# Layer 3 of a four-layer decoder: the filmed attention's first norm, context, queries and search issued from within the self attention before it

## The chip, the core and the metric

One Trainium2 chip, of which the program uses one core. Its engines are TensorE (PE, matrix products; PEld is its weight load), VectorE (DVE), ScalarE (ACT), GpSimd (POOL) and SyncE (SP, which issues the transfers). Each engine runs its own instructions in order, and engines wait for each other through semaphores. The metric is device time in microseconds (us), lower is better.

## The reference, cut to what matters

A pre-norm decoder of four layers on x, 2 batches of 512 tokens of 128 features. Each layer is self attention, cross attention to a context of 77 rows of 96 features, and a feed-forward part. Layer 3's first two parts are those in question:

```python
x = x + _L3_attn_ref(_layernorm(x), ...)                  # 16 heads of 8, causal
h = _layernorm(x)
x = x + _L3_xattn_ref(h, ctx_768, ...)

def _L3_xattn_ref(x_text, x_vision, ...):                 # 4 heads of 32, K_TOP = 32
    Q = x_text @ Wq;  K = x_vision @ Wk
    scores = where(mask, einsum(Q, K) / sqrt(32), -inf)
    topv, topi = top_k(scores, 32);  probs = softmax(topv)
    attn_mean = (probs scattered to topi).mean(heads)
    c_t = (attn_mean @ (x_vision @ Wv)) * text_mask
    x = layernorm(x_text, g_norm_in, b_norm_in)           # a second norm, of the normed input
    x = x * (1 + gate * scale_in(c_t)) + gate * shift_in(c_t)
    y = s4d(x, ...)                                       # a convolution along the tokens, by a Fourier transform
    y = y * (1 + gate * scale_out(c_t)) + gate * shift_out(c_t)
    ...                                                   # a feed-forward and a last norm
```

## The kernel before, in words

Features lie on the 128 partitions and tokens on the free axis; a half (512 columns) is one batch. Everything is float32. Each stage is a class with one method for each engine (`tensor`, `scalar`, `vector`, `pool`); the main program calls them stage by stage, so the order of the calls in a method is the order of that engine's queue, written by hand. Eight PSUM banks (`c.bank[0]` to `[7]`, 128x512) hold what PE writes.

`LayerNorm` works on two halves. For each: `center` (PE, one product with a centring matrix), `square` (ACT), `take` (DVE copies the centred half), `deviate` (PE, four one-column products), `root` (ACT, square root), `invert` (DVE), `spread` (PE, four products that spread the reciprocal over a bank), `scale` (DVE). `prime` (L314) makes ACT load the square root's table.

`NarrowSelf` (l3a) goes through 8 quads of heads (four of each batch), each in three steps. PE forms scores in a ring of three banks (0 to 2, `ring`, L2197), DVE takes row maxima from them, PE turns the maxima, DVE subtracts them from the queries (`shift_queries`, L2468), PE forms shifted scores in banks 3 to 6 (`shifted`), ACT exponentiates them (`exps`, L2374), POOL cuts them to the causal part (L2424), and PE weighs the values (`weigh`, bank 7). For batch 1 the end is: `take_out` (ACT, L2382), `turn_sums`, `invert` (L2474 to L2482), `spread` (L2302), `divide` (L2492), `project` and `add` (L2499), which adds to x. In what follows shifted(6,2) is step 2 of quad 6.

`FilmedAttention` (l3x) then runs its norm (both halves), context projections, query projections (`Projections`, two of 512 columns) and a second norm of the same input (`rstd_in`, `spread_second_norm`). Then for each of 8 tiles t of 128 tokens: PE forms `score`s of 4 heads x 77 in bank t % 2 (from the third on after `exp_ready` of tile t - 2, which has read that bank), ACT copies them (L3392), DVE finds the largest 32 in four rounds of max and replace (`search`, L3520 and L3531), ACT exponentiates with the peaks of the first round (L3409), POOL masks (L3550, L3554), ACT sums (L3487) and scales (L3494), and PE averages the heads (`turn_average`, products of `scaled_h` with the scaled rows). Between them PE also forms the taps of the convolution in four quarters (`taps.tensor`, 32 products of 16 columns each), which ACT takes (L3089) and SP moves; after tile 3 come the context's weighing and the film.

Of the kernel before, what the change touches and what calls it, by code (L numbers as in the profile page):

```python
# [20 lines left out]
P = 128  # L21
# [424 lines left out]
class Projections:  # L446
# [3 lines left out]
    def __init__(self, c, jobs, follows=False, norm=None, early=0):  # L450

        self.c, self.jobs, self.follows, self.norm, self.early = c, jobs, follows, norm, early
        self.first = c.proj_count
        c.proj_count += len(jobs)
# [4 lines left out]
    def place(self, k, lhsT, rhs):  # L461
        return self.c.bank[4 + k % 4][0:lhsT.shape[1], 0:rhs.shape[1]]
# [1659 lines left out]
class NarrowSelf:  # L2122
# [13 lines left out]

    SLOTS = (0, 2, 1, 3)
# [7 lines left out]
    def __init__(self, c, ln, index, s):  # L2145
        self.c, self.ln, self.index, self.s = c, ln, index, s
        self.norm = ln.use(c.x, c.h, (c.x_ready, 2 * index + 2))
        self.q, self.q_slots = c.part(0, N), c.part(N, 4, S)
        self.k_spare = c.part(3072, 2, N)
        self.mask = c.part(5120, S)  # L2150
        self.out, self.expanded = c.part(5632, 2, S), c.part(6656, S)
        self.recips = c.part(7168, 16, 4)
        self.v = c.part(10240, NT, 384)
        self.peaks = [c.turned_probs[:, 0, :], c.turned_probs[:, 1, :], c.bent[:, 0, :]]
        self.scratch = c.part(7680, 4, S)
        self.filled = c.since("narrow_constants_filled")
# [12 lines left out]
        self.expanded_ready = c.since("narrow_recips_expanded")  # L2169
        self.places, self.taken = self.order()  # L2170

# [25 lines left out]
    def ring(self, key):  # L2197
        return self.c.bank[4 if key == ("end", B - 1) else self.places[key] % 3]
# [18 lines left out]
    def tensor(self, pe):  # L2217
# [129 lines left out]
    def scalar(self, act):  # L2347
# [84 lines left out]
    def vector(self, dve):  # L2432
# [665 lines left out]
class FilmedAttention:  # L3098
# [10 lines left out]
    def __init__(self, c, ln, index):  # L3109
# [8 lines left out]
        self.work = c.part(scratch, 2, 4 * L)  # L3118
        self.k_heads = c.part(scratch + 8 * L, 4, B * L)
# [17 lines left out]
        self.norm = ln.use(c.x, c.h, (c.x_ready, 2 * index + 2))  # L3137
# [9 lines left out]
        self.context = Projections(c, jobs)  # L3147
        jobs = []
        for i in range(2):
            jobs.append((self.q[:, 512 * i:512 * i + 512], c.par(s, "wq"), c.h[:, 512 * i:512 * i + 512], None,  # L3150
                         1.0))
        self.proj = Projections(c, jobs, follows=True, norm=ln.done(self.norm), early=1)
# [33 lines left out]
        self.film_const = c.sb("film_const", [P, 4])  # L3186

# [7 lines left out]
    def take_context(self, dve):  # L3195
        self.context.vector(dve)
# [3 lines left out]
    def spread_second_norm(self, pe):  # L3200

        c = self.c
        pe.wait_ge(self.rstd_in_ready, 1)
        for i in range(2):
            for g in range(TT):
                last = c.mm(c.bank[2 + i][:, g * P:(g + 1) * P], self.rstd_in[:, i, g:g + 1].broadcast_to([P, P]),
                            c.const("ident"))
            last.then_inc(self.rstd_in_spread, 1)
# [65 lines left out]
    def tensor(self, pe):  # L3274
        c = self.c
        self.ln.tensor(pe, self.norm, self.context.tensor)
        self.proj.tensor(pe)
        pe.wait_ge(self.k_ready, 4)
        pe.wait_ge(*self.proj.done())
        for t in range(NT):  # L3280
            b, bank = t // TT, c.bank[t % 2]
            if t >= 2:
                pe.wait_ge(self.exp_ready, t - 1)
            c.mm(bank[:, 0:4 * L].rearrange("p (h l) -> p h l", h=4), self.q[:, t * P:(t + 1) * P],
                 self.k_heads[:, :, b * L:(b + 1) * L], stop=False)

            c.mm(bank[:, 0:4 * L], c.ones_bf[:], c.key_mask[:, b, :], start=False).then_inc(self.scores_ready, 1)
            if t == 0:
                self.spread_second_norm(pe)
            if 1 <= t <= 4:  # L3290
                self.taps.tensor(pe, t - 1)
# [7 lines left out]
            if t >= 2:  # L3299
                self.turn_average(pe, t - 2)  # L3300
# [14 lines left out]
        ln, ffn, out, then = self.ln, self.norm_ffn, self.norm_out, self.then_norm  # L3315
# [78 lines left out]
    def scalar(self, act):  # L3394
        c = self.c
        self.ln.scalar(act, self.norm)
        for i in range(2):
            c.nc.scalar.activation(self.rstd_in[:, i, :], c.bank[2 + i][:, 0:4], ACT.Sqrt, bias=c.const("eps_squared"),
                                   scale=1.0 + EPS).then_inc(self.std_in_ready, 1)
        self.copy_scores(act, 0)  # L3400
        for t in range(NT):
# [12 lines left out]
            if t:  # L3414
                self.scale_by_sums(act, t - 1)
            if t + 1 < NT:
                self.copy_scores(act, t + 1)
            if t == 0:
                for i in range(2):
                    act.wait_ge(self.rstd_in_spread, i + 1)  # L3420
                    c.nc.scalar.copy(self.xn[:, i * S:(i + 1) * S], c.bank[2 + i][:, :]).then_inc(self.rstd_in_taken, 1)
            if 1 <= t <= 4:
# [7 lines left out]
        self.scale_by_sums(act, NT - 1)  # L3430
# [37 lines left out]
    def turn_average(self, pe, t):  # L3468
# [5 lines left out]
        if t == 0:  # L3474
            pe.wait_ge(self.rstd_in_taken, 2)
# [5 lines left out]
    def scale_by_sums(self, act, t):  # L3481
# [6 lines left out]
        last.then_inc(self.summed, 1)  # L3488
        act.wait_ge(self.inverted, t + 1)
# [8 lines left out]
    def search(self, dve, t):  # L3498
# [35 lines left out]
        last.then_inc(self.selected, 1)  # L3534
# [70 lines left out]
    def vector(self, dve):  # L3605
        c, v = self.c, self.c.nc.vector
        self.ln.vector(dve, self.norm, self.take_context)
        self.proj.vector(dve)
        dve.wait_ge(self.std_in_ready, 2)
        v.reciprocal(self.rstd_in, self.rstd_in).then_inc(self.rstd_in_ready, 1)  # L3610
        self.fill_film_const(dve)
        for t in range(NT):
            self.search(dve, t)
# [4 lines left out]
        ln, ffn, out, then = self.ln, self.norm_ffn, self.norm_out, self.then_norm  # L3618
# [63 lines left out]
def decoder_kernel(nc, inputs, out):  # L3682

    with ExitStack() as ctx:
# [13 lines left out]
        l3x = FilmedAttention(c, ln, 10)  # L3698
# [30 lines left out]
        def _(pe):  # L3729
# [9 lines left out]
            l3a.tensor(pe)  # L3739
# [4 lines left out]
        def _(act):  # L3744
# [10 lines left out]
            l3a.scalar(act)  # L3755
# [17 lines left out]
        def _(dve):  # L3773
# [11 lines left out]
            l3a.vector(dve)  # L3785
# [128 lines left out]
```

## Time and profile before

| | |
|---|---|
| median of 3 runs | 1359.5 us (1355.67 to 1361.33) |
| the profiled execution's own time | 1355.04 us |
| its span, first to last instruction | 1353.2 us |
| busy share: PE, DVE, ACT, POOL | 94%, 52%, 40%, 19% |
| mean granted TensorE clock | 0.953 |

Busy PE is not PE at its peak, as its clock is 1.2 or 2.4 GHz (0.5 or 1.0 in the rows) and the ends of matmuls are modelled. A float32 product appears as two matmul records in the trace. L212 is the helper that issues all matmuls; tiles of large buffers appear as `arena`.

### The profile page before, as it was taken

The numbers are of one execution on the slowest core, as the hardware profiler recorded it, in microseconds if no ns is written. First come the engines' busy times: TensorE is split into PE (matmuls) and PEld (weight loads), VectorE is DVE, ScalarE is ACT, GpSimd is POOL, SyncE is SP. The second block draws the span as 40 slices with busy tenths as digits, with TensorE's granted clock in tenths as the row PEclk, the third lists the DMA queues.
The fourth block names the chain that finished last, engine by engine and source line by source line (L and its number), as shares of the span: only waits on it lengthen the run. The fifth ranks groups of instructions, "written<-read, shape, count | busy, mean of one in ns | idle before, by whom it ended". The sixth has DMA issues, their size and how long they took to land.

```text
span 1353.2 us, 19034 instructions
## 1 busy us (share of the span) xinstructions
PE 1276.9 (94%) x7006; PEld 703.1 (52%) x7006; DVE 698.7 (52%) x1913; ACT 535.8 (40%) x1234; POOL 259.0 (19%) x338
## 2 busy tenths in 40 slices
PE   7999999968999999999999989999999899999999
PEld 4764444446744444546546644344555467644443
DVE  5744333334555533477577654633567478235433
ACT  3355122224325322236336426433435536344233
POOL 0116000050101300000000201499723423000000
PEclk9999999969969999999999989999979977999999
DMA  7000100000000100100000000010110001000100
GB/s 287 1 1 4 62 29 24 17 34 2 2 1 0 34 33 17 47 1 2 1 1 2 1 1 1 0 63 16 53 73 1 1 1 56 1 0 0 47 31 16
DMA packets 8266, 32.65 MB, mean 24 GB/s; under 512 B 1296, under 2 KB 2416, under 8 KB 7536
## 3 DMA queue, kind: packets, MB, share of 16 engines
q1 hardware_dynamic: 8176, 31.46, 6.4%
q8 instruction: 56, 0.92, 0.3%
q14 instruction: 34, 0.28, 0.1%
HBM read 30.67 MB, written 0.52 MB: 23 GB/s over the span
## 4 chain that ended last, share of the span: by engine, by line
PE 89%; DVE 6%; ACT 3%; issue 1%; POOL 1%; DMA 0%; POOLq 0%; SPq 0%; DVEq 0%; ACTq 0%
PE bank L212 82%; PE bank L666 3%; DVE arena L1281 1%; PE bank L1878 1%; PE bank L693 1%; DVE arena L2049 1%; PE bank L855 0%; ACT ln_squares L319 0%; PE bank L1144 0%; PE bank L2256 0%; DMA early_params<-in_params_l0a 0%; DVE ln_centered L344 0%; ACT hidden L2374 0%; PE bank L1910 0%; DVE arena L491 0%
## 5 line engine op out<-in xcount | busy, mean ns | idle before, releaser
L2895 DVE TENSOR_TENSOR arena<-arena,bank 128x512 f32<-128x512 f32 (+1 forms) x240 | 160.5, 684 | 285.8 <-PE bank L212 167.2
L212 PE MATMUL bank<-arena 128*32 128x16 f32 (+14 forms) x1972 | 249.5, 416 | 24.7 <-DVE arena L2049 5.2
L212 PE MATMUL bank<-h,expert_weights 128*128 128x512 f32 (+1 forms) x536 | 264.9, 597 | 1.2 <-ACT arena L2773 1.2
L212 PE MATMUL bank<-arena,expert_weights 128*128 128x512 f32 (+1 forms) x480 | 237.8, 593 | 0.4 <-DVE arena L2895 0.4
L212 PEld LDWEIGHTS bank<-arena 32*128 32x128 f32 (+5 forms) x1972 | 143.9, 193 | 92.0 <-issue 30.7
L212 PEld LDWEIGHTS bank<-h,expert_weights 128*128 128x128 f32 (+1 forms) x536 | 99.8, 189 | 124.6 <-issue 117.3
L212 PEld LDWEIGHTS bank<-arena,expert_weights 128*128 128x128 f32 (+1 forms) x480 | 90.9, 190 | 109.1 <-issue 94.1
L2773 ACT ACTIVATE arena<-bank 128x512 f32<-128x512 f32 (+1 forms) x112 | 66.8, 596 | 198.1 <-PE bank L212 198.1
L212 PE MATMUL bank<-scaled_h,expert_weights 128*128 128x512 f32 x168 | 85.8, 592 | 0.0
L2773 ACT ACTIVATE arena<-bank,params_l3f 128x512 f32<-128x512 f32 x64 | 43.4, 687 | 77.4 <-PE bank L212 77.3
L2773 ACT ACTIVATE arena<-bank,params_l2f 128x512 f32<-128x512 f32 x64 | 43.4, 687 | 68.7 <-PE bank L212 68.6
L744 POOL COPY arena<-l2a_recips 128x512 f32<-128x512 f32 x16 | 9.8, 613 | 300.2 <-DVE l2a_recips L775 300.2
L2458 DVE CUSTOM_DVE_ANT_0 arena<-bank,arena 128x128 f32<-128x128 f32 (+3 forms) x128 | 56.4, 488 | 21.0 <-PE bank L212 20.6
L727 ACT ACTIVATE probs<-probs,peaks 128x128 f32<-128x128 f32 (+2 forms) x64 | 35.3, 552 | 80.4 <-DVE peaks L766 80.4
L2790 POOL TENSOR_TENSOR arena<-arena 128x512 f32<-128x512 f32 (+1 forms) x28 | 36.1, 1296 | 97.9 <-ACT arena L2779 97.9
L212 PE MATMUL bank<-arena,early_params 128*128 128x128 f32 (+2 forms) x250 | 49.3, 351 | 4.1 <-DVE arena L784 2.0
L212 PEld LDWEIGHTS bank<-scaled_h,expert_weights 128*128 128x128 f32 x168 | 31.2, 186 | 40.9 <-issue 39.8
L212 PE MATMUL bank<-h,early_params 128*128 128x512 f32 x96 | 44.1, 610 | 0.8 <-DVE x L799 0.8
L727 ACT ACTIVATE hidden<-hidden,peaks 128x128 f32<-128x128 f32 (+2 forms) x64 | 35.3, 552 | 19.8 <-DVE peaks L766 19.8
L212 PEld LDWEIGHTS bank<-arena,early_params 128*128 128x128 f32 (+1 forms) x250 | 32.0, 191 | 16.1 <-issue 9.3
L766 DVE CUSTOM_DVE_ANT_0 probs<-bank,arena 128x128 f32<-128x128 f32 (+2 forms) x64 | 28.2, 488 | 22.8 <-PE bank L212 22.8
L319 ACT ACTIVATE ln_squares<-bank 128x512 f32<-128x512 f32 x28 | 16.7, 596 | 55.6 <-PE bank L212 55.6
(366 smaller groups left out, 1847.7 us busy)
## 6 DMA issues: line engine op xcount, KB each, us to landing
expert_weights<-in_l0f_experts SPq DMA_DIRECT2D x8, 768.0 KB, 4.6
expert_weights<-in_l1f_experts SPq DMA_DIRECT2D x8, 544.0 KB, 3.6
expert_weights<-in_l2f_experts SPq DMA_DIRECT2D x8, 512.0 KB, 3.5
early_params<-in_dft SPq DMA_DIRECT2D x2, 2048.0 KB, 10.4
expert_weights<-in_l3f_experts SPq DMA_DIRECT2D x8, 512.0 KB, 3.8
early_params<-in_params_l2a SPq DMA_DIRECT2D x1, 2061.5 KB, 10.7
params_l3x<-in_params_l3x SPq DMA_DIRECT2D x1, 1288.5 KB, 13.5
early_params<-in_params_l0x SPq DMA_DIRECT2D x1, 1024.5 KB, 7.0
```

The lines of the kernel that those rows point to most:

```text
L212: return self.nc.tensor.matmul(out, lhsT, rhs, start=start, stop=stop, skip_group_check=True)
L319: c.nc.scalar.activation(self.squares[0:r, i * k:(i + 1) * k], c.bank[u["banks"][i]][0:r, 0:k], ACT.Square).then_inc(self.squares_ready, 1)
L666: last = c.nc.tensor.transpose(c.bank[3 + side][:, i * P:(i + 1) * P], self.probs(2 * k + side)[:, i * P:(i + 1) * P], c.const("ident"))
L693: last = c.nc.tensor.transpose(c.bank[7][:, qt * P:(qt + 1) * P], self.expanded[:, qt * P:(qt + 1) * P], c.const("ident"))
L727: last = c.nc.scalar.activation(values, values, ACT.Exp, bias=c.peaks[:, peak:peak + 1], scale=-1.0, accum_out=c.totals[:, total:total + 1])
L766: last = c.nc.vector.tensor_tensor_reduce(self.probs(2 * k + side)[:, at:at + n], c.bank[(2 * k + side) % 3][:, at:at + n], self.mask[:, S ...
L1281: v.tensor_reduce(self.peaks[:, n % 2, at:at + 3 * (P + 1) + 1:P + 1], self.ring(key)[:, 0:4 * K].rearrange("p (u k) -> p u k", u=4), AX.X ...
L1878: last = c.nc.tensor.transpose(self.ring(("turn", n))[:, t * P:(t + 1) * P], self.peaks[:, b, t, j * P:(j + 1) * P], c.const("ident"))
L2458: last = v.tensor_tensor_reduce(self.scratch[:, self.places[key] % 4, at:at + width], self.ring(key)[:, at:at + width], self.mask[:, S - w ...
L2773: c.nc.scalar.activation(self.slot(k), c.bank[2 + k % self.banks][0:w, :], func, bias=bias, scale=1.0).then_inc(self.bent_ready, 1)
L2790: self.c.nc.gpsimd.tensor_tensor(self.slot(k), self.slot(k), self.linear[0:w, k % 3, :], ALU.mult).then_inc(self.product_ready, 1)
L2895: v.tensor_tensor(self.slot(k), self.slot(k), other, ALU.mult).then_inc(self.hidden_ready, 1)
```

## The change

The filmed attention's work on the first batch is issued by the self attention's methods, which now get the next stage as `then`. Its place in each queue:

- PE: `center` of the first half behind turn of the last maxima in quad 6, the context products behind shifted(6,2), `deviate` behind weigh(6,1); after the last weigh `spread`, then between the last steps of the self attention the query projection of batch 0 and the scores of tiles 0 and 1. The self attention's `project` of batch 1 comes last.
- ACT: `square` ahead of the last exponentials of quad 6; behind the last exponentials the root table and the roots of both norms, then `take_out`, a load of the exponential's table, and the copy of the first scores.
- DVE: context copies, centred copy and film constants around the sums of quad 6; then the reciprocals, the scaled half, the query copy, and the searches of tiles 0 and 1. The self attention's `add` of batch 1 stands behind the second of the four rounds of search 0.

The second batch's norm and queries are issued in `FilmedAttention`, between the scores, the taps and the averages of the first. Banks are given by hand (`at`, `ring_end`, `last`), two buffers move within the arena, the second norm's reciprocal is split into halves, and `scale_by_sums` into `sum_probs` and `divide_by_sums`. The arithmetic is the same.

```diff
@@ class Projections
+        bank, column = self.at[k - self.first] if self.at else (4 + k % 4, 0)
@@ class NarrowSelf, tensor
             turn_peaks(n + 1)
+            if n == 6:
+                then.ln.center(pe, then.norm, 0)
...
             shifted(n, 2)
+            if n == 6:
+                self.wait_taken(pe, ("turn", self.QUADS - 1))
+                then.context.tensor(pe)
...
             if n == 6:
+                pe.wait_ge(*then.context.done())
+                then.ln.deviate(pe, then.norm, 0)
                 turn_sums(1, 0)
         weigh(self.QUADS - 1, 2)
+        then.ln.spread(pe, then.norm, 0)
         turn_sums(1, 1)
+        then.proj[0].tensor(pe)
         spread(1)
+        then.score(pe, 0)
+        then.score(pe, 1)
         project(1)
@@ class NarrowSelf, scalar
+            if n == 6:
+                then.ln.square(act, then.norm, 0)
             exps(n, 2)
+        then.ln.prime()
+        then.roots(act, 0)
         take_out(self.QUADS - 1)
+        c.act_then(act, c.nc.scalar.activation(then.table_primer[:], c.const("eps"), ACT.Exp))
+        then.copy_scores(act, 0)
@@ class NarrowSelf, vector
             if n == 6:
+                then.take_context(dve)
+                then.ln.take(dve, then.norm, 0)
                 invert(1, 0)
+                then.fill_film_const(dve)
+        then.invert_norms(dve, 0)
+        then.ln.scale(dve, then.norm, 0)
         invert(1, 1)
+        then.proj[0].vector(dve)
         divide(1)
-        add(1)
+        then.search(dve, 0, {1: lambda: add(1)})
+        then.search(dve, 1)
@@ class FilmedAttention
+    def score(self, pe, t):
+        c, b, bank = self.c, t // TT, self.c.bank[t % 2]
+        if t == 0:
+            pe.wait_ge(self.k_ready, 4)
+        if t % TT == 0:
+            pe.wait_ge(*self.proj[b].done())
+        if t >= 2:
+            pe.wait_ge(self.exp_ready, t - 1)
...
@@ class FilmedAttention, tensor
-        self.ln.tensor(pe, self.norm, self.context.tensor)
-        self.proj.tensor(pe)
...
+        self.spread_second_norm(pe, 0)
+        self.score(pe, 2)
+        self.score(pe, 3)
+        ln.center(pe, norm, 1)
+        self.taps.tensor(pe, 0)
+        ln.deviate(pe, norm, 1)
+        self.taps.tensor(pe, 1)
+        ln.spread(pe, norm, 1)
+        self.spread_second_norm(pe, 1)
+        self.turn_average(pe, 0)
+        self.proj[1].tensor(pe)
+        self.turn_average(pe, 1)
+        for t in range(TT, NT):
+            self.score(pe, t)
+            if t == 4:
+                self.taps.tensor(pe, 2)
+                self.taps.tensor(pe, 3)
...
-            if t >= 2:
-                self.turn_average(pe, t - 2)
+            self.turn_average(pe, t - 2)
@@ class FilmedAttention, scalar
+            if t == 1:
+                self.copy_scores(act, 2)
+                self.sum_probs(act, 0)
+                self.ln.square(act, self.norm, 1)
+                self.ln.prime()
+                self.roots(act, 1)
+                self.take_second_norm(act, 0)
+                self.divide_by_sums(act, 0)
...
@@ class FilmedAttention, vector
-        self.ln.vector(dve, self.norm, self.take_context)
-        self.proj.vector(dve)
...
+        ln.take(dve, norm, 1)
+        self.invert_norms(dve, 1)
+        self.search(dve, 2, {1: lambda: ln.scale(dve, norm, 1)})
+        self.proj[1].vector(dve)
+        for t in range(3, NT):
             self.search(dve, t)
```

## Rows read from the trace of the kernel before

**Rows 1.** The page's chain that ended last, shares of the span by engine.
```profile
PE 89%; DVE 6%; ACT 3%; issue 1%; POOL 1%; DMA 0%; POOLq 0%; SPq 0%; DVEq 0%; ACTq 0%
```

**Rows 2.** The chain in order of time: start us, us, what.
```profile
1078.55 0.68 PE bank L212 x8
...
1098.49 34.24 PE bank L212 x322
```

**Rows 3.** Window of PE's long run: us, busy (instructions) by engine, PEclk, DMA, GB/s.
```profile
1098.50:1132.70 34.20, 34.20 (x322) 28.45 (x322) 30.46 (x260) 21.56 (x98) 13.26 (x14) 0.70 0.01 2
```

**Rows 4.** Windows of 4 us, columns as in rows 3.
```profile
1084.00:1088.00 4.00, 4.00 (x5) 1.51 (x6) 0.69 (x1) 0.46 (x1) 0.00 (x0) 0.50 0.01 4
...
1108.00:1112.00 4.00, 4.00 (x60) 3.85 (x60) 3.82 (x33) 2.72 (x16) 2.21 (x3) 0.50 0.00 0
...
1116.00:1120.00 4.00, 4.00 (x63) 4.00 (x62) 3.83 (x34) 3.79 (x19) 1.85 (x2) 0.91 0.02 4
```

**Rows 5.** Timeline, last quads and the self attention's end: start us, us, engine, line, operation.
```profile
1066.36 0.71 PE L212 MATMUL bank<-arena 32*128 32x256 f32 x8
1067.09 1.21 ACT L2374 ACTIVATE probs<-bank 128x256 f32<-128x256 f32 x4 [1.01 <-PE bank L212]
1068.35 1.07 PE L212 MATMUL bank<-hidden,arena 128*32 128x384 f32 x16 [1.28 <-POOL hidden L2424]
1069.93 1.14 PE L212 MATMUL bank<-arena 32*128 32x512 f32 x8
1076.11 1.21 ACT L2374 ACTIVATE hidden<-bank 128x256 f32<-128x256 f32 x4 [0.99 <-PE bank L212]
1079.86 1.28 ACT L314 ACT_TABLE_LOAD   x1
1079.95 0.83 DVE L2474 SCALAR_TENSOR_TENSOR arena<-arena,consts 128x512 f32<-128x512 f32 x1 [9.25 <-ACT arena L2382]
1081.79 1.09 PE L2302 MATMUL bank<-consts,arena 128*128 128x128 f32 x4 [1.18 <-DVE arena L2482]
1082.92 0.69 DVE L2492 TENSOR_TENSOR arena<-arena,bank 128x512 f32<-128x512 f32 x1 [1.27 <-PE bank L2302]
```

**Rows 6.** Timeline of the filmed attention's norm, context and queries.
```profile
1088.78 0.43 PE L212 MATMUL bank<-context,params_l3x 96*128 96x154 f32 x2
1088.98 0.60 ACT L319 ACTIVATE ln_squares<-bank 128x512 f32<-128x512 f32 x1 [0.85 <-PE bank L212]
1089.48 1.84 PE L212 MATMUL bank<-consts,ln_squares 128*128 128x1 f32 x16
1092.12 3.59 PE L212 MATMUL bank<-consts,ln_rstd 128*128 128x128 f32 x16 [0.80 <-DVE ln_rstd L351]
1095.55 2.07 PE L212 MATMUL bank<-h,params_l3x 128*128 128x512 f32 x4
```

**Rows 7.** Timeline of PE beside the searches: second norm's spread, score, taps, average.
```profile
1099.42 2.05 PE L212 MATMUL bank<-consts,peaks 128*128 128x128 f32 x16
...
1114.23 1.24 PE L212 MATMUL bank<-arena 128*128 128x308 f32 x2
1115.76 4.37 PE L212 MATMUL bank<-arena 128*32 128x16 f32 x64
1120.06 1.99 PE L212 MATMUL bank<-scaled_h,arena 128*77 128x128 f32 x8
```

**Rows 8.** Timeline, the first two searches' first rounds and the second exponentials.
```profile
1099.97 0.66 DVE L3520 MAX8 totals<-arena 128x8 f32<-128x77 f32 x4 [0.91 <-ACT arena L3392]
...
1105.68 0.67 DVE L3520 MAX8 totals<-arena 128x8 f32<-128x77 f32 x4
...
1106.62 0.97 ACT L3409 ACTIVATE probs<-bank,peaks 128x77 f32<-128x77 f32 x4
```

**Rows 9.** Timeline: the last scaling on ACT, and the last averages on PE.
```profile
1154.03 1.11 ACT L3494 ACTIVATE arena<-probs,peaks 128x77 f32<-128x77 f32 x4 [0.31 <-DVE peaks L3540]
...
1158.44 1.91 PE L212 MATMUL bank<-scaled_h,arena 128*77 128x128 f32 x16
```

More of the change, by code:

```diff
@@ L461, in place @@
     def place(self, k, lhsT, rhs):
-        return self.c.bank[4 + k % 4][0:lhsT.shape[1], 0:rhs.shape[1]]
+        bank, column = self.at[k - self.first] if self.at else (4 + k % 4, 0)
+        return self.c.bank[bank][0:lhsT.shape[1], column:column + rhs.shape[1]]
     def tensor(self, pe):
@@ L2170, in __init__ @@
         self.places, self.taken = self.order()
+        self.ring_end = [self.places[key] % 3 for key in (("c", self.QUADS - 1, 3), ("turn", self.QUADS - 1))]
     def order(self):
@@ L2197, in ring @@
     def ring(self, key):
-        return self.c.bank[4 if key == ("end", B - 1) else self.places[key] % 3]
+        last = {("sums", B - 1, 1): 3, ("spread", B - 1): 5, ("end", B - 1): 4}
+        return self.c.bank[last[key] if key in last else self.places[key] % 3]
     def probs(self, g):
@@ L2215, in wait_taken, with tensor @@
         engine.wait_ge(*self.ring_taken.at(self.taken[self.places[key]]))
[L2217 removed]
+    def tensor(self, pe, then):
         c, s = self.c, self.s
@@ L3107, with __init__ @@
     K_TOP = 32
-    def __init__(self, c, ln, index):
+    def __init__(self, c, ln, index, before):
         self.c, self.ln, self.index, s = c, ln, index, "l3x"
@@ L3117, in __init__ @@
         scratch = n1 + 4736 + 384
-        self.work = c.part(scratch, 2, 4 * L)
-        self.k_heads = c.part(scratch + 8 * L, 4, B * L)
+        self.work = c.part(n1 + 6656, 2, 4 * L)
+        self.k_heads = c.part(n1 + 12288, 4, B * L)
         self.k_ready = c.sem("l3x_k_ready")
@@ L3136, in __init__ @@
         self.taps_spectrum = c.part(scratch + 11264, 8, D)
-        self.norm = ln.use(c.x, c.h, (c.x_ready, 2 * index + 2))
+        self.norm = ln.use(c.x, c.h, (c.x_ready, 2 * index + 2), banks=(before.ring_end[0], 6),
+                           deviations=(before.ring_end[1], 7))
         self.rstd_in = c.peaks[:, 48:56].rearrange("p (i g) -> p i g", i=2)
@@ L3195, in take_context @@
     def take_context(self, dve):
+        dve.wait_ge(self.c.proj_ready, self.context.first + 3)
         self.context.vector(dve)
@@ L3198, in take_context, with spread_second_norm, roots, invert_norms @@
         split_heads(self.c, self.k, self.k_heads, self.k_ready, "wide_heads")
-    def spread_second_norm(self, pe):
+    def spread_second_norm(self, pe, i):
         c = self.c
[L3203 to L3208, printed above, removed]
+        pe.wait_ge(self.rstd_in_ready, i + 1)
+        for g in range(TT):
+            last = c.mm(c.bank[2 + i][:, g * P:(g + 1) * P], self.rstd_in[:, i, g:g + 1].broadcast_to([P, P]),
+                        c.const("ident"))
+        last.then_inc(self.rstd_in_spread, 1)
+    def roots(self, act, i):
+        c = self.c
+        self.ln.root(act, self.norm, i)
+        c.nc.scalar.activation(self.rstd_in[:, i, :], c.bank[self.norm["deviations"][i]][:, 0:4], ACT.Sqrt,
+                               bias=c.const("eps_squared"), scale=1.0 + EPS).then_inc(self.std_in_ready, 1)
+    def invert_norms(self, dve, i):
+        self.ln.invert(dve, self.norm, i)
+        dve.wait_ge(self.std_in_ready, i + 1)
+        self.c.nc.vector.reciprocal(self.rstd_in[:, i, :], self.rstd_in[:, i, :]).then_inc(self.rstd_in_ready, 1)
+    def take_second_norm(self, act, i):
+        act.wait_ge(self.rstd_in_spread, i + 1)
+        self.c.nc.scalar.copy(self.xn[:, i * S:(i + 1) * S], self.c.bank[2 + i][:, :]).then_inc(self.rstd_in_taken, 1)
+    def score(self, pe, t):
[6 more added lines that the diff above has]
+            pe.wait_ge(self.exp_ready, t - 1)
+        c.mm(bank[:, 0:4 * L].rearrange("p (h l) -> p h l", h=4), self.q[:, t * P:(t + 1) * P],
+             self.k_heads[:, :, b * L:(b + 1) * L], stop=False)
+        c.mm(bank[:, 0:4 * L], c.ones_bf[:], c.key_mask[:, b, :], start=False).then_inc(self.scores_ready, 1)
     def second_norm(self, pool, i):
@@ L3275, in tensor @@
         c = self.c
-        self.ln.tensor(pe, self.norm, self.context.tensor)
-        self.proj.tensor(pe)
[L3278 to L3281, printed above, removed]
-            if t >= 2:
[L3283 to L3291, printed above, removed]
+        ln, norm = self.ln, self.norm
+        self.spread_second_norm(pe, 0)
[15 more added lines that the diff above has]
+                self.taps.tensor(pe, 3)
             if t == 6:
@@ L3395, in scalar @@
         c = self.c
[L3396 to L3400, printed above, removed]
+        self.copy_scores(act, 1)
         for t in range(NT):
@@ L3413, in scalar @@
                 self.take_ct(act, 0)
-            if t:
-                self.scale_by_sums(act, t - 1)
-            if t + 1 < NT:
-                self.copy_scores(act, t + 1)
[L3418 to L3422, printed above, removed]
+            if t == 1:
[6 more added lines that the diff above has]
+                self.divide_by_sums(act, 0)
+            elif t:
+                self.sum_probs(act, t - 1)
+                self.divide_by_sums(act, t - 1)
+            if 2 <= t and t + 1 < NT:
+                self.copy_scores(act, t + 1)
+            if t == 2:
+                self.take_second_norm(act, 1)
+                self.taps.scalar_take(act, 0)
+                self.taps.scalar_take(act, 1)
+            if 3 <= t <= 4:
                 self.taps.scalar_take(act, t - 1)
@@ L3496, in scale_by_sums, with search @@
         last.then_inc(self.attn_ready, 1)
-    def search(self, dve, t):
+    def search(self, dve, t, beside={}):
         c, v = self.c, self.c.nc.vector
@@ L3533, in search @@
                     replaced[h] = step(last)
-        last.then_inc(self.selected, 1)
+                else:
+                    last.then_inc(self.selected, 1)
+            if i in beside:
+                beside[i]()
         dve.wait_ge(self.selected, t + 1)
@@ L3606, in vector @@
         c, v = self.c, self.c.nc.vector
-        self.ln.vector(dve, self.norm, self.take_context)
-        self.proj.vector(dve)
[L3609 to L3612, printed above, removed]
+        ln, norm = self.ln, self.norm
+        ln.take(dve, norm, 1)
[3 more added lines that the diff above has]
+        for t in range(3, NT):
             self.search(dve, t)
```

44 lines of the change are left out of this document (24 added, 20 removed).

## The prediction, made before the change was run

> **What bounds the kernel now.** I read the page's chain first: 89% of the path that ended last is TensorE (PE) [rows 1]. Then the chain in order of time, from the last quads of the layer 3 self attention on [rows 2]. Three stretches matter. Up to the last weigh of the quads, which ends at 1079.2 us, the path hops between exponentials (ACT), the causal cut (POOL) and PE. From there to 1098.5 stands a serial block: turn the sums, divide, project, add, then the norm, the queries and the first scores of the filmed attention, each engine waiting for the next. From 1098.49 PE runs 34.24 us without a gap, to the end of the first batch's averages at 1132.7. The windows [rows 3] say the same: PE is busy 34.20 of 34.20 us, DVE 30.46, so DVE's top-32 search runs beside PE and is not the bound. At the other end, the last averages could have been turned from 1155.1 (end of the last scaling), and PE came to them at 1158.44 [rows 9]: DVE's chain has 3.3 us of slack, and an earlier first search is worth only what it moves of PE's run.
>
> The granted clock [rows 4]: 0.50 for 1084 to 1088, behind the waits around 1080; 0.50 for 1108 to 1112, where PE did nothing but the 16-column tap products; 0.91 for 1116 to 1120, behind a dense turn and scores. So PE is at 1.2 GHz after waits and after taps, at 2.4 after dense products. What that costs: sixteen spread products take 3.59 us at 1092 [rows 6] and 2.05 at 1099 [rows 7].
>
> **The change, part by part.**
>
> A. Inside quads 6 and 7, before the last exponentials. PE gets one centre product of 512 columns ahead of shifted(6,2): half of the two 512-column projections at 1095.55, 2.07/2 = 1.0 us [rows 6]. Shifted(6,2) then begins at 1067.4 instead of 1066.36 [rows 5]. ACT squares (0.60 us [rows 6]) beside that; the last exponentials of quad 6 start at 1068.1 instead of 1067.09. PE then does the three context products, 0.7 us (1088.78 to 1089.48 in [rows 6]), up to 1068.8, where it waited for POOL until 1068.35 anyway; weigh(6,1) 1.0, deviations 0.92 (1.84/2), turn of sums 0.6: shifted(7,0) at 1071.3 instead of 1069.93. The wait for the context's copies (three small ones, at most 0.69 each) ends under weigh(6,1) or up to 1 us behind it; I take under. So +1.4 us. Bounds: 0 if all lay in waits, 1.0 + 0.7 + 0.92 = 2.6 if nothing did. Quad 7 moves as a whole by 1.4: its exponentials end at 1077.3 + 1.4 = 1078.7 [rows 5], its last weigh at 1079.2 + 1.4 = 1080.6 [rows 2]. DVE's part (context copies, head split, centred copy 0.69, film constants: some 3 us) is free: DVE idles 9.25 us ahead of 1079.95 [rows 5], and nothing is queued behind it but the sums.
>
> B. Behind the last exponentials. ACT loads the root table (1.28 [rows 5], some 1.5 with its primer), from 1078.7 to 1080.2, and takes both roots to 1080.7; the copy of the output, queued behind them, needed weigh's 1080.6 anyhow. Then, at 2.4 GHz (and at 1.2 in brackets): the reciprocal and the spread of the root, 2.05/2 = 1.0 [rows 7] (3.59/2 = 1.8 [rows 6]), end at 1081.8 (1082.6); the input is scaled, 0.69, by 1082.5 (1083.3); DVE merges, inverts and expands the sums, 1.7 (1079.95 to 1081.65, where PE's spread takes over [rows 5]), by 1084.2 (1085.0); the query projection, 1.0 (1.7), is ready by 1083.5 (1085.4), and its copy, 0.69, ends at 1084.9 (1086.1); PE's spread of the sums, 1.09 in the row at 1.2, ends there too, or at 1086.5. From the first scores to the first search the kernel before took 1.5 us (1098.49 [rows 2] to 1099.97 [rows 8]); here 1.5 (2.1). The first search starts at 1086.5 (1088.5) instead of 1099.97. The exponential table's load (1.28 again) ends at 1082.8, hidden by the projection. The self attention's own end moves the other way: its projection stands behind two scores and ends at 1087.9 (1091), its addition comes after two rounds of the search, and x is whole at 1090 (1092). The second batch's centre, behind score 3, needs it only at 1095.7.
>
> C. The new wait. PE's queue now reads: spread of the second root, score 2, score 3, centre 1, taps 0. Score 3 reuses the bank of score 1 and waits for its exponentials: search 0 (1099.97 to 1105.68 = 5.7) + addition 0.69 + 1.9 (from 1105.68 to the end of the second exponentials, 1107.6 [rows 8]) = 8.3 us after the first search starts, so 1094.8. PE has run dry at 1089.8 (three scores, the projection and a spread from 1084.9 on, 4.9 us): 5.0 us idle, where before its taps filled such time. Queued behind are both the second norm and all four taps.
>
> D. From there PE works again without a gap. Its list up to the fourth turn of averages, at the clock I expect of each (dense after idle or taps 1.2 GHz, dense after dense 2.4). Prices: score 1.5 at 1.2 GHz (1114.23 to 1115.76 [rows 7]) and 0.9 at 2.4 (1098.49 [rows 2] to 1099.42 [rows 7]), an average 1.8 to 2.0 (1120.06 [rows 7]) and by half of that 0.9 to 1.0, taps 4.3 (1115.76 to 1120.06 [rows 7]), projection or centre 1.0 (2.07/2 [rows 6]) and 1.7 by the spread's ratio of 3.59/2.05, deviations 0.9 (1.84/2 [rows 6]). In order: score 3 1.3, centre 1.5, taps 4.3, deviations 0.9, taps 4.3, spread 1.8, second spread 1.8, average 1.5, query projection 1.0, average 0.9, score 0.9, two taps 8.6, average 1.8, score 1.5, average 2.0: sum 34.1. It ends at 1094.8 + 34.1 = 1128.9, where the kernel before ended at 1132.7. So 3.8 us earlier (1.8 with the later start in B). Against a start 13.5 us earlier, 5 went into the wait and the rest into work that used to stand before it (half the norm, half the queries).
>
> DVE in that time: the second norm's reciprocals wait for roots behind taps 0 and the deviations, to 1102.5 or so, 4 us after search 1; the scaled half waits for its spread; searches 3 to 5 then keep to PE. Its slack of 3.3 us stands. ACT has one table load more than B's (roots, then exponentials again, 2.6 us), inside those waits. POOL's second norm now stands ahead of the second mask and delays it to about 1109, before the sums that need it are inverted. No transfer is added, and none changes its place in SP's queue. From the averages on the code is as before, so the 3.8 us reach the end.
>
> **Sum.** The profiled execution took 1355.04 us (span 1353.2 and 1.8 around it): 1355.0 - 3.8 = 1351.2. It stands 4.5 below the median of the three runs, 1359.5, which is the number compared: 1355.7.
>
> **Rivals.**
> 1. The clock stays at 1.2 GHz from score 3 to the fourth average. The same list with the 1.2 GHz rows: score 1.5 (three times), centre 1.7, taps 17.2, deviations 0.9, both spreads 3.6, averages 1.8 three times and 2.0, projection 1.7 is 37.0. With B's late start, 1088.5 + 8.3 + 37.0 = 1133.8: 1.1 us slower, 1360.6; with the early one 0.9 faster. It decides from 37.9 us on at the early start, from 35.9 at the late one. For it: the 5 us gap and taps split by a single short product. Against: before, one turn and one score between taps brought 0.91 for 1116 to 1120 [rows 4].
> The Trainium skill says in "TensorE: Matmul & The Clock Gate", "HAM oscillation — how this bites in real kernels", that waits between bursts of products put the clock back, so that each burst starts cold. By that rule this rival's sum would hold, 1360.6; the trace agrees for the waits around 1080 [rows 4].
> 2. The clock stays at 2.4 GHz. Scores 0.9, centre and projection 1.0, spreads 1.0, averages 0.9 to 1.0: the list falls to 28.5, plus some 1.6 of waits for the scaling that the averages read: 1094.8 + 30.1 = 1124.9. That is 7.8 us faster, 1351.7. DVE would then be about the bound. Against it: the taps of 1108 to 1112 ran at 0.50, and the turn behind taps at 1120.06 takes 1.99 [rows 7], a 1.2 GHz price.
> 3. The added work in the quads costs its upper bound, 2.6 us, and the wait for the context's copies another: 1 to 2 us less gain, 1357.5. Against: DVE has nothing else there.
>
> **How the numbers follow.** Forecast 0.55, with its own range 1353.5 to 1358 (B's two starts, 1 us of clock); rival 1 0.18, rival 2 0.17, rival 3 0.10. The range takes in rivals 1 and 2 and 1 to 2 us of the runs' scatter (1355.67 to 1361.33): 1349.5 to 1361.5. Faster or slower by over 0.5% (6.8 us, about what a measurement of this kernel can tell from no change): rival 2 mostly reaches it, 0.15; rival 1 does only with scatter, 0.05; within it 0.80.
>
> **What the new profile should show.** First search near 1086.5 to 1088.5; shifted(7,0) 1.4 later; PE idle some 5 us before score 3; DVE idle about 4 before the third search; the copy of the first averages about 3.8 earlier. I am wrong if PE's list from score 3 is under 30 or over 38 us, if PE waits in quad 6 for the context, or if a later stage moves by itself through its clock.

## The result, and the profile after

The changed kernel takes 1353.45 us (median of 20 runs, 1348.6 to 1360.07), the kernel before, on the same chip and in turn with it, 1357.37 us (20 runs, 1353.45 to 1361.68). The ratio is 0.997, 95% interval 0.9956 to 0.9984. So the change is worth 3.9 us, 0.3%. The profiled execution of the changed kernel took 1355.56 us, with a span of 1353.4 us. Medians and ratios in this document are of fast runs; one run, of the version called tokens first, ran at a clock of 0.549 throughout, took 2131.13 us and is left out of them.

The spans of the two traces differ by 0.2 us and say nothing about the change, because the traces differ by more than that before the change begins. I therefore count from a product that both have and no edit touches: PE's turn of quad 7's maxima, the product with `bent` on line 2260 (2256 before). In the changed kernel it stands here (start us, us, engine, line, operation):

```profile
1072.23 0.65 PE L2260 MATMUL bank<-consts,bent 128*128 128x128 f32 x4
```

Before, it came at 1065.77. Of these 6.46 us, 5.0 are there at layer 0's first addition to x (30.85 us against 25.84); where the rest arises is told under what stays open. To set a time of the changed trace beside one of before, subtract 6.46.

From that product to the copy of the fourth average, and from there to the copy of the last film shift of batch 1, both kernels run the same 486 and 292 matmul records. The windows, before and then after (us, busy and instructions of PE, PEld, DVE, ACT, POOL, granted clock, DMA share, GB/s):

```profile
1065.77:1132.76 66.99, 59.62 (x486) 43.32 (x482) 40.89 (x285) 32.41 (x125) 24.21 (x29) 0.77 0.01 2
1132.76:1188.01 55.25, 51.88 (x292) 37.11 (x292) 26.74 (x154) 24.76 (x85) 7.99 (x8) 0.91 0.10 34
```

```profile
1072.23:1136.20 63.97, 56.49 (x486) 41.42 (x482) 41.22 (x285) 35.00 (x128) 23.68 (x29) 0.76 0.01 2
1136.20:1188.33 52.13, 47.37 (x292) 35.35 (x292) 26.69 (x154) 24.43 (x84) 7.95 (x8) 1.00 0.10 36
```

The first stretch is 3.02 us shorter, the second 3.12. Subtract PE's busy time from each: PE idles 7.37 us in the first stretch before and 7.48 after, 3.37 and 4.76 in the second. PE waits no less than it did. The same records are simply done in less busy time, 3.13 and 4.51 us less.

In the first stretch the mean granted clock is no higher (0.76 against 0.77); what changed is which products run at 2.4 GHz. Four groups of PE's products in that stretch, before and then after (busy us, mean ns of one, idle time before them): the averages, the self attention's projection, the second norm's spreads, the deviations.

```profile
L212 PE MATMUL bank<-scaled_h,arena 128*77 128x128 f32 x32 | 8.0, 430 | 0.0
L212 PE MATMUL bank<-arena,params_l3a 128*128 128x512 f32 x2 | 2.0, 1124 | 0.9 <-DVE arena L2492 0.9
L212 PE MATMUL bank<-consts,peaks 128*128 128x128 f32 x16 | 2.1, 281 | 0.0
L212 PE MATMUL bank<-consts,ln_squares 128*128 128x1 f32 x16 | 1.8, 245 | 0.0
```

```profile
L212 PE MATMUL bank<-scaled_h,arena 128*77 128x128 f32 x32 | 6.2, 358 | 0.0
L212 PE MATMUL bank<-arena,params_l3a 128*128 128x512 f32 x2 | 1.1, 644 | 0.0
L212 PE MATMUL bank<-consts,peaks 128*128 128x128 f32 x16 | 3.0, 348 | 0.0
L212 PE MATMUL bank<-consts,ln_squares 128*128 128x1 f32 x16 | 2.9, 304 | 0.0
```

Besides, the scores fall from 6.4 to 5.7 us, the spread of the self attention's sums from 1.1 to 0.6 and the spreads of the first norm from 3.6 to 3.2. Not everything gains: the second half's norm now stands behind the wait and between the taps, where the clock is 0.50.

PE's rows of the changed kernel in order of time, first the quads and the queries:

```profile
1072.72 1.02 PE L212 MATMUL bank<-x,consts 128*128 128x512 f32 x2
...
1076.21 1.05 PE L212 MATMUL bank<-consts,ln_squares 128*128 128x1 f32 x8
...
1087.02 1.16 PE L212 MATMUL bank<-consts,ln_rstd 128*128 128x128 f32 x8
...
1088.96 1.12 PE L212 MATMUL bank<-h,params_l3x 128*128 128x512 f32 x2 [0.34 <-DVE h L362]
...
1100.84 1.39 PE L212 MATMUL bank<-arena 128*128 128x308 f32 x2 [5.13 <-ACT probs L3464]
...
1102.53 2.08 PE L212 MATMUL bank<-x,consts 128*128 128x512 f32 x2
1104.54 4.37 PE L212 MATMUL bank<-arena 128*32 128x16 f32 x64
1108.84 1.87 PE L212 MATMUL bank<-consts,ln_squares 128*128 128x1 f32 x8
1110.63 4.37 PE L212 MATMUL bank<-arena 128*32 128x16 f32 x64
1114.93 2.08 PE L212 MATMUL bank<-consts,ln_rstd 128*128 128x128 f32 x8
```

The eight spread products at 1087.02 take 1.16 us, where sixteen took 3.59 in [rows 6]. The centre, 1.02 us in the quads, takes 2.08 at 1102.53, behind the 5.13 us wait. Deviations take 1.05 in the quads and 1.87 between the taps. The chain in order of time (start us, us, what) answers to [rows 2]:

```profile
1099.57 0.22 ACT peaks L3459
1099.82 0.98 ACT probs L3464 x4
1100.84 35.34 PE bank L212 x325
1136.20 0.59 ACT arena L3434
1136.84 1.14 PE bank L212 x2
...
1138.48 1.12 ACT probs L3552 x8
...
1151.58 1.11 ACT arena L3563 x4
1152.69 0.48 ACT arena L3443
1153.21 9.17 PE bank L212 x80
```

PE's long run, 34.24 us in [rows 2], is now 35.34 us for nearly the same count (325 against 322). Its windows (columns as above) answer to [rows 3, 4]:

```profile
1100.80:1136.20 35.40, 35.32 (x325) 29.80 (x325) 24.68 (x198) 20.70 (x91) 11.53 (x13) 0.60 0.01 2
1100.00:1104.00 4.00, 3.16 (x5) 1.10 (x5) 4.00 (x36) 2.21 (x13) 0.83 (x1) 0.50 0.00 0
...
1120.00:1124.00 4.00, 4.00 (x37) 2.84 (x36) 3.86 (x30) 3.46 (x17) 2.68 (x3) 1.00 0.02 4
...
1128.00:1132.00 4.00, 4.00 (x51) 3.96 (x50) 3.81 (x34) 3.00 (x18) 1.84 (x2) 0.50 0.00 0
1132.00:1136.00 4.00, 4.00 (x16) 2.74 (x14) 3.11 (x28) 2.15 (x9) 1.81 (x2) 0.50 0.03 8
1136.00:1140.00 4.00, 3.33 (x10) 1.45 (x9) 3.48 (x31) 3.42 (x16) 0.00 (x0) 1.00 0.41 99
```

Behind the averages the clock is 1.00 from 1136 on. In the kernel before it stayed at 1.2 GHz through the same products: `1136.00:1140.00` there has 0.53. The two timelines of these products, before and after:

```profile
1133.39 3.10 PE L212 MATMUL bank<-arena 77*128 77x512 f32 x4 [0.67 <-ACT arena L3375]
...
1136.79 3.44 PE L212 MATMUL bank<-arena,params_l3x 128*128 128x512 f32 x4
...
1162.82 5.40 PE L212 MATMUL bank<-arena,params_l3x 128*128 128x512 f32 x8 [0.68 <-ACT arena L3380]
```

```profile
1136.84 1.65 PE L212 MATMUL bank<-arena 77*128 77x512 f32 x4 [0.67 <-ACT arena L3434]
...
1138.65 1.98 PE L212 MATMUL bank<-arena,params_l3x 128*128 128x512 f32 x4
...
1153.21 7.41 PE L212 MATMUL bank<-arena,early_params 128*128 128x128 f32 x64 [1.71 <-ACT arena L3443]
...
1164.84 3.70 PE L212 MATMUL bank<-arena,params_l3x 128*128 128x512 f32 x8 [0.68 <-ACT arena L3439]
```

Three groups save 1.45, 1.46 and 1.70 us, 4.6 together. PE then waits 1.71 us at 1153.21, where it waited 0.68 before, and 0.36 for a scaling at 1140.99: 3.2 net, of the 3.12 by which the stretch is shorter.

### The profile page after: what moved, and what is told of

The parts are those of the page before. It is cut to its first block, busy times and chain, and to the rows that moved or that the text cites. A ratio compares the mean times of both kernels' runs of the same rounds, so it can differ in the third digit from the quotient of the medians.

```text
span 1353.4 us, 19023 instructions
## 1 busy us (share of the span) xinstructions
PE 1273.9 (94%) x6986; PEld 705.4 (52%) x7006; DVE 699.1 (52%) x1914; ACT 538.1 (40%) x1238; POOL 258.4 (19%) x338
## 4 chain that ended last, share of the span: by engine, by line
PE 88%; DVE 7%; ACT 3%; issue 1%; DMA 0%; POOLq 0%; POOL 0%; SPq 0%; DVEq 0%; ACTq 0%
PE bank L212 81%; PE bank L667 3%; DVE arena L1282 1%; PE bank L1879 1%; PE bank L694 1%; DVE arena L3600 1%; DVE arena L2050 1%; PE bank L856 0%; DMA early_params<-in_params_l0a 0%; PE bank L2260 0%; PE bank L1145 0%; ACT ln_squares L319 0%; DVE peaks L3589 0%; PE bank L1911 0%; ACT arena L1228 0%
## 5 line engine op out<-in xcount | busy, mean ns | idle before, releaser
L212 PE MATMUL bank<-consts,ln_rstd 128*128 128x128 f32 x224 | 37.4, 329 | 2.2 <-DVE ln_rstd L351 1.2
```

The costliest lines, as they stand in the source:

```text
L212: return self.nc.tensor.matmul(out, lhsT, rhs, start=start, stop=stop, skip_group_check=True)
```

## The experiments

"Distance" below is the time from the turn of quad 7's maxima to the copy of the fourth average, and to the copy of the last film shift. Before has 66.99 and 122.24, the changed kernel 63.97 and 116.10.

**The changed kernel again**, unchanged.

> The changed kernel once more, unaltered, as the yardstick of its call. The distance used in all runs is that on TensorE from the turn of quad 7's maxima to the end of the fourth turn of averages: 66.9 us in the trace before, 63.9 in the trace after. If the gain is made there (theory 1), it is again 63 to 65 and the time 0.2 to 0.4% below before. If it came from clock luck elsewhere (rival), the distance again lies near 64 but the time falls within 0.1% of before.

1353.76 us (12 runs), ratio 0.9966 [0.9948, 0.9984]; distances 63.98 and 116.12. The gain and the local distances repeat.

**Taps in the wait.** Score 3 goes behind centre 1 and the first taps.

```diff
         self.score(pe, 2)
-        self.score(pe, 3)
         ln.center(pe, norm, 1)
         self.taps.tensor(pe, 0)
+        self.score(pe, 3)
```

> TensorE's queue has centre 1 and taps 0 ahead of score 3, so that the 5.1 us wait for the second exponentials is filled. Theory 1 (TensorE's run sets the end, the wait was lost time): the distance falls by 4 to 6.5 us, to 57.5 to 60, the time by 3 to 6 us more than the changed kernel. Rival (VectorE's searches set the end, TensorE would only wait elsewhere): the distance falls by under 2 us and the time stays with the changed kernel.

1347.0 us (6 runs), 0.9918 [0.9895, 0.9942], 6.8 below the changed kernel's median on the same chip. Distances 57.54 and 109.69, so 6.4 less at both. Its PE rows:

```profile
1090.77 1.12 PE L212 MATMUL bank<-x,consts 128*128 128x512 f32 x2 [0.40 <-DVE x L2520]
1091.83 5.36 PE L212 MATMUL bank<-arena 128*32 128x16 f32 x66
```

The 5.13 us of idling are gone, but for 0.40 spent waiting for x: 4.7 of the 6.4. The centre runs at 2.4 GHz (1.12 against 2.08), 1.0 more. The wait for the bank was lost time on the path that sets the end. That the whole time fell by about as much is in part chance, as the stages ahead of the turn and behind the film differ too in its trace (see what stays open).

**Dense work in the wait.** Five repeats of a centring product, whose results are overwritten, fill it; nothing else is moved.

```diff
         self.score(pe, 2)
+        for _ in range(5):
+            c.mm(c.bank[3][:, :], c.const("center128"), c.x[:, 0:512])
         self.score(pe, 3)
```

> Five more centring products of 512 columns, whose results are overwritten, fill the 5.1 us wait ahead of score 3 (4.7 us at 2.4 GHz); nothing else moves. Theory 1 with the clock as forecast (the idle time puts score 3 and the centre at 1.2 GHz, the taps put the rest there anyway): score 3 and centre together fall from 3.7 to about 2 us, the distance by 1.5 to 2, the time by 1 to 2. Rival (the wait itself, by its clock, costs the whole stretch): the run from score 3 to the fourth average falls by over 4 us. If the taps alone set the clock: no change of either.

1350.36 us (6 runs), 0.9936 [0.9917, 0.9955]. Distance 62.08, so 1.9 less, although PE does more. Its PE rows:

```profile
1093.87 4.56 PE L212 MATMUL bank<-x,consts 128*128 128x512 f32 x10
1099.07 0.79 PE L212 MATMUL bank<-arena 128*128 128x308 f32 x2 [0.64 <-ACT probs L3466]
1099.79 0.30 PE L212 MATMUL bank<-key_mask,ones_bf 1*128 1x308 bf16 x1
1100.02 1.12 PE L212 MATMUL bank<-x,consts 128*128 128x512 f32 x2
```

Score 3 and the centre take 2.01 us (1099.07 to the taps at 1101.08) instead of 3.70. So the wait costs itself and 1.7 us of clock on the two products directly behind it, nearly all of the 1.9, and not the clock of the whole stretch. The whole time is 3.4 us under the changed kernel's median on the same chip, where 1 to 2 were expected; the distance does not explain the rest.

**Deviations ahead of the first taps**, so that the third search starts sooner.

```diff
-        self.taps.tensor(pe, 0)
         ln.deviate(pe, norm, 1)
+        self.taps.tensor(pe, 0)
```

> The second half's deviations stand ahead of taps 0 instead of behind it: VectorE's third search can start 3 to 4 us earlier (its 4.95 us wait for the roots goes), while TensorE waits some 0.7 us for the squares. Theory 1 (TensorE's run sets the end): the distance grows by 0.5 to 1 us, the time moves by no more than 1. Rival (the searches set the end): the distance and the time fall by 3 to 4 us.

The third search starts 3.5 us earlier (35.54 against 39.07 behind the turn). The distance grows by 0.3, to 64.26; PE has a new wait of 0.69 ahead of the deviations:

```profile
1104.01 1.86 PE L212 MATMUL bank<-consts,ln_squares 128*128 128x1 f32 x8 [0.69 <-ACT ln_squares L319]
```

The searches do not set the end here, PE does. The time, 1356.62 us (12 runs), 0.9982 [0.9964, 0.9999], is 2.9 above the changed kernel's median on the same chip, where at most 1 was expected; 0.3 of that is explained. In its trace the stretch from the last film shift to the last addition to x, which the edit does not touch, takes 164.2 us instead of 162.0.

**Before, twice more.**

> The kernel before, unaltered, for a second trace of it. If the local distances belong to the kernel and not to one execution, the distance from the turn of quad 7's maxima to the fourth average is again 66.5 to 67.5 us, and that to the copy of the last film shift (122.2 in the first trace, 116.1 in both traces of the changed kernel) 121.5 to 123. If the 3.1 us that the changed kernel gains behind the averages are clock luck of one trace (rival), the second distance comes out at 118.5 to 120.5.

> As for the second trace of the kernel before: 66.5 to 67.5 us to the fourth average under both theories; 121.5 to 123 to the last film shift if the gain behind the averages belongs to the change, 118.5 to 120.5 if it is luck of one trace.

1359.5 and 1356.03 us, one execution each. The distances are 67.00 and 122.25 in both, with 0.91 of clock behind the averages. Three equal traces make it unlikely that the first had been slow there by chance.

**Out of the quads.** The first half's centre goes ahead of the last weigh; context and deviations go behind it, the square behind the root table's load, DVE's copies behind the loop.

```diff
-            if n == 6:
-                then.ln.center(pe, then.norm, 0)
...
+        then.ln.center(pe, then.norm, 0)
         weigh(self.QUADS - 1, 2)
+        then.context.tensor(pe)
+        pe.wait_ge(*then.context.done())
+        then.ln.deviate(pe, then.norm, 0)
```

> Undoes the part inside the quads: centre, context products and deviations of the first half stand around and behind the last weigh, the squares behind the root table. Theory 1 with step A's size: the last weigh ends about 0.5 us earlier against the turn of the maxima, but the roots come 2.5 us later and with them the first search; the distance to the fourth average is 66 to 67 us, 2 to 3 more than the changed kernel, the time 1 to 3 us more. Rival (the work inside the quads costs as much as it saves): the distance stays within 0.7 us of 64.

> The kernel without the part inside the quads, for a second trace: its times stood in two groups, near 1352.5 and near 1360, and its trace came from the upper one. If the groups differ by TensorE's clock behind the averages, a trace of the lower group has the fourth average at 67.5 to 68.3 us again, but the last film shift at 117 to 119 instead of 123.6; if it comes from the upper group, both repeat.

1353.17 us (12 runs), 0.9974 [0.9956, 0.9992]; the single further execution took 1357.83. The whole time is thus not the 1 to 3 us above the changed kernel's that were expected: the two intervals overlap. The twelve times fall into two groups, eight from 1352.13 to 1353.42 and four from 1358.01 to 1361.25. The two traces, of 1361.25 and 1357.83 us, have the same kernel and the same order of work, and differ (windows to and from the copy of the fourth average; first trace, then second):

```profile
1070.38:1138.68 68.30, 58.78 (x486) 43.39 (x482) 40.75 (x286) 35.07 (x128) 23.65 (x29) 0.75 0.01 2
1138.68:1193.98 55.30, 51.92 (x292) 37.13 (x292) 26.74 (x154) 24.75 (x85) 7.97 (x8) 0.91 0.10 34
```

```profile
1071.35:1138.48 67.13, 57.15 (x486) 41.86 (x482) 40.75 (x286) 34.97 (x129) 23.69 (x29) 0.77 0.01 2
1138.48:1190.61 52.13, 47.37 (x292) 35.34 (x292) 26.64 (x154) 24.42 (x85) 7.95 (x8) 1.00 0.10 36
```

The edit costs 3.2 to 4.3 us up to the averages (expected 2 to 3), which fits that the quads hide much of this work; the 1.2 us between its two traces are clock (busy 58.78 against 57.15 for the same 486 records). The stretch behind the averages, with no edit in it, takes 55.30 us in one trace, as in the kernel before, and 52.13 in the other, as in the changed one. So the 3.1 us there are the clock's, and the order of work behind the averages does not decide them. They do not make the two groups of times: the second trace has the higher clock there and still took 1357.83 us.

**The addition first.** The projection goes ahead of scores 0 and 1, its addition ahead of search 0.

```diff
         spread(1)
+        project(1)
         then.score(pe, 0)
         then.score(pe, 1)
-        project(1)
...
-        then.search(dve, 0, {1: lambda: add(1)})
+        add(1)
+        then.search(dve, 0)
```

> The self attention's last projection and addition go back ahead of the first scores and the first search, all else as in the changed kernel. The first search starts 1.6 us later, x is whole 2.4 us earlier, and the second exponentials, for which score 3 waits, come 0.9 to 1 later. Theory 1 (that wait sets TensorE's run): the distance grows by 0.8 to 1.2 us, the time by about 1, within its interval. Rival (the second batch's x is what the second norm waits for): the distance falls by 1 to 2 us.

1354.17 us (12 runs), 0.9969 [0.9954, 0.9984]; distance 64.52, 0.5 more. The first search starts 1.76 later (22.12 against 20.36), and the wait at score 3 shrinks to 4.60. Score 3 starts 1.17 later behind the turn (29.78 against 28.61); of this the fourth average gets 0.5 back by its clock (1.44 us against 1.94). The sign fits; the size is under the 0.8 expected at least.

**Tokens first**, on top of taps in the wait: ACT takes the film's tokens ahead of the scaling of tile 6, which waits for DVE.

```diff
                 self.sum_probs(act, t - 1)
+                if t == 7:
+                    self.take_tokens(act, 0)
                 self.divide_by_sums(act, t - 1)
...
-            if t == 7:
-                self.take_tokens(act, 0)
```

> The version with taps 0 in the wait, and on ScalarE the copy of the turned tokens put ahead of the scaling of tile 6 (which waits 1.4 us for VectorE's sums). If that queue is the new wait behind the averages (TensorE idle 1.7 us ahead of the transform), the transform starts 1.0 us earlier: the distance from the turn of quad 7's maxima to the last film shift falls from 109.7 to 108.6 or 108.7, the one to the fourth average stays at 57.5, and the time is 1 us under that version. Rival (the transform waits for something else): both distances unchanged.

```profile
1139.39 7.41 PE L212 MATMUL bank<-arena,early_params 128*128 128x128 f32 x64 [0.68 <-ACT arena L3443]
```

The wait falls from 1.72 to 0.68, the second distance from 109.69 to 108.65 (1.04). The ratio is 0.9903 [0.988, 0.9926]. The median is 1342.27 us of five runs. It is the best version, ahead of both kernels. Its interval overlaps that of taps in the wait, so the 1.04 us rest on the two traces. In the changed kernel the copy needs a bank that PE ended at 1151.50, and ACT began it at 1152.60, behind the scaling of 1151.58. The Trainium skill, "PSUM — Partial Sum Buffer", section "Engine vs sequencer instructions", says that ScalarE's queue is strictly first in, first out; these rows agree.

**The changed kernel a third time.**

> The changed kernel for a third trace. The fourth average again at 63.9 to 64.1 us behind the turn of quad 7's maxima. The last film shift at 116.1 if the gain behind the averages belongs to every execution; at 120 to 122, with a time near 1360, if the executions near 1360 are those in which TensorE ran that stretch at 1.2 GHz.

1352.12 us, one execution; distances 63.96 and 116.10, clock 1.00 behind the averages. All three traces of the changed kernel have that clock, and none of the kernel before. Of the versions made from the changed kernel, the five other than out of the quads have it too: the same 292 records in 47.37 us of busy time each. No execution of the changed kernel near 1360 us was traced, so it is not shown that every one of its executions has it.

## Why the prediction was right, and where it was not

Forecast 1355.7 us against 1359.5, a gain of 3.8; measured 1353.45 against 1357.37, a gain of 3.9. That the totals meet so closely is luck. Of the 3.8 us due at the averages 3.0 came; 3.1 that the forecast left out came behind them; and some 2 of these 6.1 do not show in the medians.

**A, the work in the quads.** Forecast 1.4 us; the end of the last weigh moved from 13.42 to 14.72 us behind the turn, 1.3. PE did not wait for the context. Rival 3 falls.

**B, the first search.** Forecast 1086.5 on the scale of before at 2.4 GHz; it came at 1086.13 (1092.59 - 6.46). The clock from 1073 to 1100 was 0.97. x was whole at 1089.6 (forecast 1090).

**C, the new wait.** Forecast 5.0 us at score 3, measured 5.13. The path from search to score 3 took 8.25 (forecast 8.3). Taps in the wait shows that it is lost time.

**D, the list from score 3 to the fourth average.** Forecast 34.1, measured 35.34. The mis-sized terms are those directly behind the wait or between the taps: deviations 1.79 instead of 0.9 (start to start), centre 2.01 instead of 1.5, score 3 1.69 instead of 1.3, together 1.8 too little. The forecast's 0.9 for the deviations was half of the row at 1089.48 [rows 6], where the granted clock was 1.00, although its own list puts them behind taps, and there it was 0.50. The first average and the projection came 0.6 cheaper; taps (4.30), spreads and the rest were right to 0.1 each. The averages ended 3.0 earlier instead of 3.8. DVE waited 4.95 us ahead of the third search (forecast about 4), and shortening that wait by 3.5 us gained nothing locally. DVE's slack ahead of the last averages stands (the last scaling ends at 1157.47, PE comes at 1160.46: 3.0 against 3.3), but the chain from 1138.48 to 1153.21 now runs over DVE and ACT.

**The step that failed** is D's last: "From the averages on the code is as before, so the 3.8 us reach the end." The code is as before, its clock is not. Behind the averages 3.1 us more came in, of which a new wait of 1.0 on ACT's queue was already paid. One of the prediction's own signs of error, a later stage that moves by itself through its clock, appeared. It is shown that this is the clock (same 292 records, 47.37 us busy instead of 51.88) and that the order of work there does not decide it (out of the quads). What put the clock up in all three traces of the changed kernel and in none of the three of before is open: in both, the averages just before ran at 0.50 and a wait of 0.67 us followed.

**Rival 1** (1.2 GHz throughout) held only in part: the windows from 1100 to 1116 show 0.50, but 1120 to 1124 shows 1.00, and 0.50 comes back from 1128 on; its list was to take 37.0 us and took 35.34. The Trainium skill's rule from "TensorE: Matmul & The Clock Gate", "HAM oscillation — how this bites in real kernels", that bursts behind waits start cold, agrees with score 3's row behind 5.13 us (1.39 us) and with its 0.79 us once the wait is filled. Not every wait does so here: behind 1.71 us at 1153.21 the 64 records take 7.41 us, and before they took the same behind 0.68 us. **Rival 2** (2.4 GHz throughout) fails in the forecast stretch, though 6.1 us locally is near its 7.8.

**What stays open.** The local gain is 6.1 us and the medians differ by 3.9. In the traces the turn of quad 7's maxima comes at 1065.77, 1070.23 and 1066.77 before, and at 1072.23, 1068.89 and 1068.88 after; variants lie between 1065.86 and 1071.75. Two things make this up. Layer 0's first addition to x already comes anywhere from 25.84 to 30.85 us. From it to the turn, where no edit touches the code, the kernel before takes 1039.9, 1040.8 and 1039.9 us, the changed kernel 1041.4, 1042.9 and 1042.9, and its variants 1037.4 to 1041.3. So in the traces the missing 2 us stand ahead of the change. Where looked at, they are again a clock: between two additions to x the same 258 records take this in the kernel before, the changed kernel and taps in the wait (columns as above):

```profile
361.72:414.60 52.88, 48.22 (x258) 24.29 (x256) 29.36 (x63) 18.96 (x38) 5.02 (x6) 0.81 0.00 1
366.74:421.07 54.33, 49.68 (x258) 25.67 (x256) 29.37 (x63) 18.96 (x38) 5.02 (x6) 0.78 0.00 1
365.39:415.85 50.46, 45.88 (x258) 23.07 (x256) 29.00 (x64) 18.96 (x38) 5.02 (x6) 0.86 0.00 1
```

The 1.45 us between the first two are the rest of the 6.46 above. From the last film shift to the last addition to x both kernels take 162.0 us, variants up to 164.2. Three traces of each can't say whether the changed kernel loses those 2 us in most executions or whether this is scatter; the variants, with the same code there, show that scatter of this size occurs.

## What to carry to other kernels

Moving serial work into another stage's waits can leave an engine idling as much as before and still pay, because dense products then run at the higher clock (here the projection took 1.1 us instead of 2.0); count busy time at equal records before believing that a wait was removed. When a queue order is written by hand, look at what stands behind the first instruction that reuses a buffer: independent work moved ahead of that one wait was worth 6.4 us here, more than the whole change. And a stage whose code is untouched still needs a clock of its own in the sum.

## What the runs showed that was not expected

- The local distances of the kernel before and of the changed kernel repeat to 0.02 us between executions, while whole times of one kernel scatter by some 10 us (1348.6 to 1360.07). Out of the quads is the exception: 68.30 and 67.13.
- The 16-column tap products cost the same at either level: 64 records in 4.30 us at 0.50 (1104.54 to 1108.84), 62 in 4.23 us in the experiment with taps in the wait, where 1092 to 1096 has a granted clock of 1.00. One-column deviations do not: 1.05 and 1.87 us.
- One kernel, unchanged, was seen with both clocks in a stretch, 0.91 and 1.00, for 3.2 us.
